# A graph layer on 100,000 nodes: update gate kept in PSUM, row blocks without overlap and a short last block

## What was changed

The update gate's sigmoid is written back over its own input in PSUM, and VectorE reads it there; the tile SZ is gone, and TensorE makes that gate last of the four. The variance operation on VectorE is gone: ScalarE's square root applies 1/C and epsilon by itself. Block starts lie 4096 apart; the last block has two chunks (2048 rows, with a small overlap) and four edge tiles in the gathers, statistics, scans and means. The gathers lose their bounds check. The calls in the steps of VectorE, ScalarE and TensorE stand in another order. One more group of steps is written out behind the loops.

```diff
-STRIDE = (NODES - ROWS) // (BLOCKS - 1)
+STRIDE = ROWS
+LAST_CHUNKS = 2
+LAST_GROUPS = GC * LAST_CHUNKS
+LAST_START = NODES - P * LAST_GROUPS
...
+        def chunks_of(i):
+            return LAST_CHUNKS if i.j is None and i.off == BLOCKS - 1 else CHUNKS
+
+        def tiles_of(b):
+            return LAST_TILES if b.j is None and b.off == BLOCKS - 1 else TILES
+
+        def halves_of(b):
+            return tiles_of(b) // TH
...
-                for t in range(TILES)[:FIRST] if part == 0 else range(TILES)[FIRST:]:
+                for t in range(tiles_of(b))[:FIRST] if part == 0 else range(tiles_of(b))[FIRST:]:
...
-                                                bass.IndirectOffsetOnAxis(GIDX[:, at:at + 1], 0),
-                                                bounds_check=bound, oob_is_err=False).then_inc(gathered[b.slot], 16)
+                                                bass.IndirectOffsetOnAxis(GIDX[:, at:at + 1], 0)).then_inc(gathered[b.slot], 16)
...
-            def variance(b):
-                after("stats_e", *(f"stats{c}" for c in range(CHUNKS)))
-                ts(VAR[:, :].rearrange("p (k w) -> p k w", w=2), SSQ, 1.0 / C, EPS, ALU.mult, ALU.add).then_inc(q["var_ready"], 1)
...
-                tt(ZH[c % 2][:, :], HT[c % 2][:, :], SZ[c % 2][:, :], ALU.mult)
+                tt(ZH[c % 2][:, :], HT[c % 2][:, :], GATE[:, 1, :], ALU.mult)
...
-                stt(ZN[c % 2][:, :], SZ[c % 2][:, :], 1.0, NN[c % 2][:, :], ALU.subtract, ALU.mult, reverse0=True)\
+                stt(ZN[c % 2][:, :], GATE[:, 1, :], 1.0, NN[c % 2][:, :], ALU.subtract, ALU.mult, reverse0=True)\
...
+                reset_n(i, 0)
+                input_n(i, 0)
                 if old:
                     add_x(p, 3)
+                keep_old(i, 0)
+                take_new(i, 0)
+                scan(i, 0)
+                scan(i, 1)
+                keep_h(i)
+                reset_n(i, 1)
                 if new:
                     edge_stats(n)
-                reset_n(i, 0)
-                input_n(i, 0)
-                scan(i, 0)
-                scan(i, 1)
-                keep_old(i, 0)
-                keep_h(i)
-                take_new(i, 0)
+                input_n(i, 1)
...
-                    act.wait_ge(q["var_ready"], b.times(1, 1))
-                    act_on(VAR[:, :], VAR[:, :], ACT.Sqrt).then_inc(q["sd_ready"], 1)
+                    act.wait_ge(q["edge_stats_done"], b.times(1, 1))
+                    act.wait_ge(q["row_stats_done"], b.times(CHUNKS, chunks_of(b)))
+                    act_on(SD[:, :].rearrange("p (k w) -> p k w", w=2), SSQ, ACT.Sqrt, scale=1.0 / C, bias=EPSC[:, 0:1])\
+                        .then_inc(q["sd_ready"], 1)
...
-                wait(act, q["y_ready"], i.times(CHUNKS, c - 1))
-                act_on(SZ[c % 2][:, :], GATE[:, 1, :], ACT.Sigmoid, bias=DB[:, 1:2]).then_inc(q["sig_z"], 1)
+
+            def gate_z(i, c):
+                if c >= chunks_of(i):
+                    return
+
+                act.wait_ge(q["gates_done"], i.times(4 * CHUNKS, 4 * c + 4))
+                act_on(GATE[:, 1, :], GATE[:, 1, :], ACT.Sigmoid, bias=DB[:, 1:2]).then_inc(q["sig_z"], 1)
...
-            def gates(i, c, which=(0, 1, 2, 3)):
+            def gates(i, c, which=(0, 2, 3, 1)):
...
-                    free = (q["sig_r"], q["sig_z"], q["t_u"], q["t_u"])[g]
+                    free = (q["sig_r"], q["y_ready"], q["t_u"], q["t_u"])[g]
```

More of the change, by code:

```diff
@@ L50 @@
 AR = 5
-PER_STEP = 20
+PER_STEP = 15
 assert LAST_TILES == TH
-assert STRIDE * (BLOCKS - 1) + ROWS == NODES and EDGES <= EDGES_PADDED
+assert LAST_START <= STRIDE * (BLOCKS - 1) < NODES and EDGES <= EDGES_PADDED
 ROW_PARTS = {"EW": ALL_TILES, "WIH2": 3 * C, "WHH2": 3 * C, "OW1": 3 * C, "OW2": 3 * C, "BIC": 3, "BHC": 3}
@@ L158, in gnn_kernel @@
         SR = [sb(f"SR{i}", [P, 512]) for i in range(2)]
-        SZ = [sb(f"SZ{i}", [P, 512]) for i in range(2)]
         T = sb("T", [P, 512])
@@ L167, in gnn_kernel @@
         SHIFT = sb("SHIFT", [P, GROUPS])
-        VAR = sb("VAR", [P, GROUPS + 2 * TILES])
+        SD = sb("SD", [P, GROUPS + 2 * TILES])
+        EPSC = sb("EPSC", [P, 1])
         RSTD = sb("RSTD", [P, GROUPS + 2 * TILES])
@@ L272, in gnn_kernel, with rows @@
         gathered = [q[f"gathered{k}"] for k in range(SLOTS)]
-        def rows(t, start):
-            return t[bass.ds(start, ROWS), :].rearrange("(p g) c -> p g c", p=P)
+        def rows(t, start, groups=GROUPS):
+            return t[bass.ds(start, P * groups), :].rearrange("(p g) c -> p g c", p=P)
+        def chunks_of(i):
[4 more added lines that the diff above has]
+            return tiles_of(b) // TH
         loads = [
@@ L348, in load_next @@
             def load_next(i):
-                then = i.next().times(STRIDE)
-                then = then if isinstance(then, int) else sp.snap(then)
-                sp.dma_start(X[1 - i.par][:, :, :], rows(x, then)).then_inc(x_loaded[1 - i.par], 16)
+                if chunks_of(i.next()) == CHUNKS:
+                    sp.dma_start(X[1 - i.par][:, :, :], rows(x, i.next().times(STRIDE))).then_inc(x_loaded[1 - i.par], 16)
+                else:
+                    sp.dma_start(X[1 - i.par][:, 0:LAST_GROUPS, :], rows(x, LAST_START, LAST_GROUPS)).then_inc(x_loaded[1 - i.par], 16)
                 load_attributes(i.next())
@@ L373, in step @@
                     load_segments(i.next())
-                sp.wait_ge(q["out_done"], i.times(CHUNKS, CHUNKS))
-                sp.dma_start(rows(out, here), OUT[:, :, :]).then_inc(stored[i.par], 16)
+                sp.wait_ge(q["out_done"], i.times(CHUNKS, chunks_of(i)))
+                if chunks_of(i) == CHUNKS:
+                    sp.dma_start(rows(out, i.times(STRIDE)), OUT[:, :, :]).then_inc(stored[i.par], 16)
+                else:
+                    sp.dma_start(rows(out, LAST_START, LAST_GROUPS), OUT[:, 0:LAST_GROUPS, :]).then_inc(stored[i.par], 16)
             load_attributes(At(None, 0))
@@ L405, in _ @@
             pool.memset(CARRY[:, :], 0.0)
+            pool.memset(EPSC[:, :], EPS)
             pool.memset(ONE[:, :], 1.0).then_inc(q["zeroed"], 1)
@@ L510, in edge_stats @@
             def edge_stats(b):
-                dve.wait_ge(gathered[b.slot], b.turn(16 * 2 * TILES))
-                for t in range(TILES):
+                dve.wait_ge(gathered[b.slot], b.turn(16 * 2 * TILES) - 16 * 2 * (TILES - tiles_of(b)))
+                for t in range(tiles_of(b)):
                     last = dve.bn_stats(STATS[:, PAIRS + t, :, :].rearrange("p w k -> p (w k)"),
                                         XG[b.slot][:, t, :, :].rearrange("p w c -> p c w"))
-                making("stats_e", last)
+                last.then_inc(q["edge_stats_done"], 1)
             def centre_edges(b):
-                after("stats_e")
+                dve.wait_ge(q["edge_stats_done"], b.times(1, 1))
                 wait(dve, q["h_kept"], b.times(1))
-                making("ec", tt(EC[:, :, :, :], XG[b.slot][:, :, :, :], spread(MEAN[:, PAIRS:, :], C), ALU.subtract))
+                t = slice(0, tiles_of(b))
+                making("ec", tt(EC[:, t, :, :], XG[b.slot][:, t, :, :], spread(MEAN[:, PAIRS:PAIRS + t.stop, :], C), ALU.subtract))
             def row_stats(b, c):
+                if c >= chunks_of(b):
+                    return
                 if c == 0:
@@ L530, in row_stats @@
                                         X[b.par][:, 2 * k:2 * k + 2, :].rearrange("p g c -> p c g"))
-                making(f"stats{c}", last)
-            def variance(b):
-                after("stats_e", *(f"stats{c}" for c in range(CHUNKS)))
-                ts(VAR[:, :].rearrange("p (k w) -> p k w", w=2), SSQ, 1.0 / C, EPS, ALU.mult, ALU.add).then_inc(q["var_ready"], 1)
+                last.then_inc(q["row_stats_done"], 1)
             def rstd(b):
@@ L539, in rstd @@
                 wait(dve, q["xn_scaled"], b.times(CHUNKS))
-                making("rstd", dve.reciprocal(RSTD[:, :], VAR[:, :]))
+                making("rstd", dve.reciprocal(RSTD[:, :], SD[:, :]))
             def shifts(b):
@@ L561, in weighted @@
                 wait(dve, q["vt_done"], b.times(2))
-                stt(V[:, :, :].rearrange("p t (w c) -> p t w c", w=2), EC[:, :, :, :], 0.0, spread(RW[:, :, :], C),
+                t = slice(0, tiles_of(b))
+                stt(V[:, t, :].rearrange("p t (w c) -> p t w c", w=2), EC[:, t, :, :], 0.0, spread(RW[:, t, :], C),
                     ALU.max, ALU.mult).then_inc(q["norm_done"], 1)
             def keep_h(b):
-                stt(HO[b.par][:, :, 0:C], EC[:, :, 0, :], 0.0,
-                    spread(RSTD[:, E0:E1].rearrange("p (t w) -> p t w", w=2)[:, :, 0], C), ALU.max, ALU.mult)\
+                t = slice(0, tiles_of(b))
+                stt(HO[b.par][:, t, 0:C], EC[:, t, 0, :], 0.0,
+                    spread(RSTD[:, E0:E1].rearrange("p (t w) -> p t w", w=2)[:, t, 0], C), ALU.max, ALU.mult)\
                     .then_inc(q["h_kept"], 1)
             def reset_n(i, c):
```

(147 more changed lines are left out.)

18 lines of the change are left out of this document (12 added, 6 removed).

## The computation

```python
h = jnp.maximum(_layernorm(x, axis=-1), 0.0)
# in the layer (N = 100000, E = 25000, C = 64), with x = h:
m = x @ weight[0]
ea = (edge_attr[:, :3] @ W_e + b_e) * ew
h = jnp.concatenate([m[dst] * ew, m[src] * ew, ea], axis=-1) @ W_pre + b_pre
# per dst: mean, min, max, std of h over the edges, each scaled by 1, amp(deg), amp*att
out = jnp.concatenate([m, o_id, o_amp, o_att], axis=-1) @ W_post + b_post
gi = out @ W_ih.T + b_ih
gh = x @ W_hh.T + b_hh
r = jax.nn.sigmoid(i_r + h_r)
z = jax.nn.sigmoid(i_z + h_z)
n = jnp.tanh(i_n + r * h_n)
result = x_in + (1.0 - z) * n + z * x
```

## Where the time went without the edit

| what | before |
|---|---|
| median of 3 runs | 1010.22 us (1008.71 to 1012.56) |
| the profiled execution: time, span | 1008.81 us, 1007.1 us |
| granted TensorE clock, mean | 0.973 |
| busy share PE, DVE, ACT, POOL | 83%, 88%, 78%, 70% |
| DVE: longest wait for a gather, ahead of the edge statistics of block 1 | 12.6 us |
| last update on DVE of the rows (OUT) ends at | 977.2 us |
| last DVE operation of the edges (RES) starts at | 987.1 us |

### Profiler output for the unedited kernel

How to read it: one execution, slowest core, us unless ns; L and a number is a source line. 1 busy time by engine, 2 the same in 40 slices (tenths; PEclk the granted TensorE clock), 3 DMA queues, 4 the chain that set the end, 5 groups by cost and what they waited for, 6 DMA issues and landing times. The chain is left out here.

```text
span 1007.1 us, 15054 instructions
## 1 busy us (share of the span) xinstructions
PE 832.4 (83%) x3848; PEld 526.4 (52%) x3848; DVE 886.7 (88%) x1820; ACT 789.3 (78%) x1629; POOL 709.0 (70%) x611
## 2 busy tenths in 40 slices
PE   1167899889989989989979989989889899898970
PEld 1034555655655655555555565555565465565650
DVE  4759899989989989999899899899899899898871
ACT  1178789889889879888878878978978978888950
POOL 5777057787877877777777787777787777773214
PEclk9989999999999999999999999999999999999996
DMA  4243334344253253253253434344425325335110
GB/s 130 75 135 129 112 112 149 105 139 156 83 169 128 82 181 117 94 170 118 89 176 117 142 122 125 121 137 141 157 83 171 126 87 181 119 83 171 59 46 35
DMA packets 46143, 122.65 MB, mean 122 GB/s; under 512 B 14866, under 2 KB 17880, under 8 KB 39694
## 3 DMA queue, kind: packets, MB, share of 16 engines
q1 hardware_dynamic: 27022, 103.87, 29.8%
q0 software_dynamic: 19072, 18.33, 7.5%
HBM read 83.02 MB, written 40.37 MB: 123 GB/s over the span
## 5 line engine op out<-in xcount | busy, mean ns | idle before, releaser
L425 POOL DMA_INDIRECT XG<-in_x,GIDX x400 | 484.4, 1211 | 166.5 <-issue 118.5
L1109 PE MATMUL GATE<-HT,DW 128*128 128x512 f32 x800 | 380.4, 608 | 43.5 <-DVE U L582 28.8
L431 POOL DMA_INDIRECT out<-RES,FIRST_SIDX x196 | 220.6, 1125 | 113.0 <-issue 58.8
L920 ACT ACTIVATE XN<-X,SHIFT,RSTD 128x64 f32<-128x64 f32 x800 | 275.2, 431 | 0.6
L1109 PEld LDWEIGHTS GATE<-HT,DW 128*128 128x128 f32 x800 | 142.4, 192 | 209.7 <-issue 150.1
L1145 PE MATMUL EP<-ROWP,MST 128*128 128x128 f32 x392 | 85.0, 302 | 32.0 <-DVE MX L618 31.6
L920 ACT ACTIVATE NN<-U,DB 128x512 f32<-128x512 f32 x100 | 71.9, 719 | 39.0 <-DVE U L582 39.0
L1164 PE MATMUL EP<-SW,HOT 128*128 128x256 f32 x392 | 100.6, 379 | 0.0
L529 DVE BATCH_NORM_STATS2 STATS<-X 128x6 f32<-128x128 f32 x400 | 85.7, 284 | 10.9 <-DMA X<-in_x 9.4
L1145 PEld LDWEIGHTS EP<-ROWP,MST 128*128 128x128 f32 x392 | 66.5, 213 | 37.0 <-issue 37.0
L1100 PE MATMUL TIN<-ID,XN 128*128 128x128 f32 x400 | 64.3, 284 | 23.6 <-ACT XN L920 23.5
(11 more groups left out here) (170 smaller groups left out, 1380.9 us busy)
## 6 DMA issues: line engine op xcount, KB each, us to landing
SEG<-seg_rows SPq DMA_DIRECT2D x25, 1536.0 KB
X<-in_x SPq DMA_DIRECT2D x25, 1024.0 KB, 7.5
out<-OUT SPq DMA_DIRECT2D x25, 1024.0 KB, 5.1
XG<-in_x,GIDX POOLq DMA_INDIRECT x400
parked<-RES SPq DMA_DIRECT2D x25, 256.0 KB
out<-RES,FIRST_SIDX POOLq DMA_INDIRECT x196
ATT<-attr_rows SPq DMA_DIRECT2D x75, 30.0 KB
attr_rows<-X SPq DMA_DIRECT2D x1, 750.0 KB
```

Source lines behind the costliest of these rows:

```text
L425: pool.indirect_dma_start(XG[b.slot][:, t, w, :], None, x, bass.IndirectOffsetOnAxis(GIDX[:, at:at + 1], 0), bounds_check=bound, oob_is_er ...
L431: pool.indirect_dma_start(out, bass.IndirectOffsetOnAxis(index[:, at + t:at + t + 1], 0), results[:, t, :], None, bounds_check=bound, oob_ ...
L920: return act.activation(out_, in_, func, **kw)
L1109: mm(GATE[:, g, :], DW[:, g, :], HT[c % 2][:, :], start=True, stop=True).then_inc(q["gates_done"], 1)
```

## Measured

The edit saved 2.8% of the run time.

| what | after |
|---|---|
| median (4 runs) | 982.15 us (980.25 to 984.72) |
| the kernel before beside it (4 runs) | 1010.52 us |
| ratio, 95% interval | 0.972 [0.9691, 0.975] |
| span of the profiled execution | 980.3 us |
| mean granted TensorE clock | 0.982 |

What follows compares the result with a forecast made beforehand. The prediction took VectorE and GpSimd, both nearly full, to bound the kernel. From 1010 us it took 12 us for the last block and 12 us for the other 24 steps, giving 986 us, range 970 to 1003 us.

Steps and rivals of the forecast that it cites:

- short last block: Last block with two of four chunks: some 15 us leave VectorE's queue, counted as 12 us saved.
- the other 24 steps: All steps but the last block's: 0.5 us saved per step, 12 us in all.
- some 15 us off VectorE's queue: Last block and its preparation: chunk operations 7 us, scans 2.5, means and variances 1.5, statistics 3.4, about 1 more.
- the last edge chain: End of the last block on VectorE: this chain stays, so 12 us are counted where some 15 leave the queue.
- the final scatters: Kernel's end: twelve scatters still follow the last store unshortened, at 1.27 us each.
- Gathers without the check might cost the same: GpSimd's gathers: dropping the bounds check may leave their cost unchanged.
- GpSimd's 35.9 us a block were to hold the period: GpSimd's gathers and scatters per block keep the period, about 36.7 us, from falling far; a block's lead softens that.
- The 12.6 us wait ahead of block 1: VectorE's wait for gathers before block 1: should partly vanish because the edge statistics stand later.
- The variance operation (0.4 us): VectorE in the other 24 steps: this operation goes, 0.4 us saved in each.
- two reads of z from PSUM: Two VectorE operations read z from PSUM: put at up to 0.3 us of cost per step.
- The strongest way to slower: z's longer life in one PSUM bank and new order: +1 us waiting per step, +24 us, about 1022 us; slower 0.06.

## Looking back

### Why the prediction was right, and which of its steps were not

The forecast was 986 us in a range of 970 to 1003: 12 us from the short last block and 12 us from the other 24 steps. Measured were 982.15 us against 1010.52 us, ratio 0.972 [0.9691, 0.975].

**The main cause is double.** About half of the gain is the last block: with the last block made whole again in the kernel after, the time rose from 982.15 to 996.83 us, by 14.7 us. The other half, 14.0 us, is in the main that VectorE no longer waits for gathers that arrive late. In the kernel before, only the removal of the gathers' bounds check gave 995.59 us against 1010.84 us, while VectorE's waits for gathers fell from 31.5 to 15.2 us. In the kernel after they are 1.6 us, all ahead of block 0, and with the check put back there 2.9 us, at 983.22 us. So the rest of the change removes them too; which part of it does was not tried apart.

**The last block was mis-sized, 12 us for 14.7.** The forecast counted some 15 us off VectorE's queue and kept back 3 us because the last edge chain stays. Measured between a whole and a short last block, VectorE has 12.9 us less work in the last step and the step is 12.3 us shorter (33.4 and 21.1 us between the last two stores). In the step ahead it has 3.2 us less work, but the step is only 0.6 us shorter (35.2 and 34.6 us). The forecast had the final scatters follow the last store as before, and there a gain was missed: from the last store on the kernel takes 27.8 instead of 29.7 us. With half the rows that store lands sooner, and the scatters start 3.4 us after its issue and no longer 4.6 us; they now wait for VectorE's results, and no longer for the store. So the total came near by terms that partly made up for each other.

**The 24 steps were right in sum (12.2 us up to the next-to-last store) and wrong in parts.**

- Gathers without the check might cost the same: this step failed. The check's own price is about 0.05 us a gather (the shortest took 0.99 us with it and 0.94 us without). Alone in the kernel before, its removal took the mean gather of the whole run from 1.21 to 1.06 us, as fewer of them were long (over 1.06 us: 91 of 336 instead of 161 of 337, from 100 us on).
- GpSimd's 35.9 us a block were to hold the period: GpSimd was rightly named as the second limit, but the bound moved, to 32.7 us a block, below VectorE's 34.1 us of busy time. Even so the sixteen looped steps got shorter by only 0.5 us each, from 37.0 to 36.5 us.
- The 12.6 us wait ahead of block 1 was to vanish in part. The wait did, wholly, and so did the 16.0 us of later ones. But at block 1 the time did not go with it: the second block's store was issued at 134.7 us before and at 135.3 us after, with 7.0 us of waiting for ScalarE's first gate in its place, and 3.7 us for rows instead of 2.7 us.
- The variance operation (0.4 us) went from VectorE and was counted as gain, and two reads of z from PSUM as a cost of up to 0.3 us a step. The reads cost nothing (677 against 679 ns, and 684 against 685 ns). But new order, z in PSUM, no variance operation and block starts 4096 apart are together no gain once the gathers are in time: the kernel before without the check and with four straight steps took 991.34 us, the kernel after with a whole last block 996.83 us. Looped steps average 36.1 us in the first and 36.5 us in the second. Which of the four costs it was not tried apart; the trace has VectorE waiting 5.1 us in 400 for ScalarE's squares, which the old order did not.
- The forecast had no term for the loops. A loop return costs VectorE up to 3.0 us before the next operation, and the change writes four more steps straight. Of the 12.2 us, 5.7 us lie in these four steps, 0.6 us of them through the short last block. Alone in the kernel before the straight steps were worth nothing (1009.43 us), as VectorE's waits for gathers grew from 31.5 to 34.4 us. Together with the missing check they were worth 3.3 to 4.3 us more. So the sum of 12 us for the 24 steps came out partly by luck: a term that was left out stood in for gains that did not come.

**The strongest way to slower** was a longer life of z in its one bank and a new order that add 1 us of waiting per step. At most in a mild form it is there: order, z in PSUM, variance operation and block starts together cost 4.6 to 5.5 us, of 24 feared. How near the order is to that edge shows another run: with the check back, moving only the edge statistics to the head of the step made 983.2 us into 1028.2 us, with VectorE idle 1.5 us in a usual step for the reset gate of the second row chunk, and with 13.3 us more of waiting for gathers, nearly all of it ahead of block 1, where the new place of the statistics had ended that wait.

**The gains do not add.** In the kernel before the missing check is worth 15.2 us, in the kernel after with the check back it is worth 1.1 us (983.22 against 982.15, inside the noise): there VectorE's waits for gathers are small with and without it. A path that starts at the kernel before gives -15.2 (check), -4.3 (straight tail), +5.5 (order, z in PSUM, variance, block starts), -14.7 us (short last block). Taken in another order the shares would be others.

What could not be settled: which part of the change makes a checked gather shorter (1.09 us in the kernel after with the check back, 1.23 us in the kernel before). It is not the place of the edge statistics, as with them back at the head of the step it took 1.08 us. In the kernel before every long gather ran beside an operation of VectorE that reads two tiles from SBUF; z in PSUM takes two such operations away, and the new order moves the others. Neither was tried alone. An estimate from these runs is that the kernel before with the check gone, the straight tail and the short last block alone would take 991.3 - 14.7 = 977 us; it was not run, and takes it that the short last block is worth the same there.

### What to carry to other kernels

Where two engines are both over 90% full, count each one's demand for a block with its issue gaps: here 35.9 us on one against 34.5 us busy on the other, so that a little off the gathers' cost freed the period until the other engine set it. A saving on one of them is refilled by waits for the other (the straight tail, 1.4 us alone and 4.3 us with the check gone), so try the cheap cure of the second limit first and by itself. Cut a ragged last block to its real size; its latency is not hidden by a next one.

### What the runs showed of the hardware

The bounds check of an indirect gather is not free. The shortest was 0.99 us with it and 0.94 us without, and in the kernel after the mean was 1.09 us with it and 1.03 us without. In the kernel before the mean fell by 0.15 us a gather, more than the check's own price, as fewer gathers were long.

A gather was long beside some operations of VectorE. In the kernel before, from 100 us on, 161 of 337 gathers took over 1.06 us. All of them ran beside an operation of VectorE that reads two tiles from SBUF; the 82 that ran beside none took 1.00 us on average, and none over 1.06 us. Not every gather beside such an operation was long. Two gathers and what VectorE did meanwhile, first statistics of one tile, then a subtraction of two:

```profile
575.28 1.00 POOL L425 DMA_INDIRECT XG<-in_x,GIDX  x1 [0.30 <-issue]
575.47 1.66 DVE L513 BATCH_NORM_STATS2 STATS<-XG 128x6 f32<-128x128 f32 x8 [2.06 <-DMA XG<-in_x,GIDX]
585.45 2.04 POOL L425 DMA_INDIRECT XG<-in_x,GIDX  x1 [0.30 <-issue]
585.39 1.22 DVE L521 TENSOR_TENSOR EC<-XG,STATS 128x1024 f32<-128x1024 f32 x1
```

A loop return stopped VectorE for 2.7 to 3.0 us in the kernel before and for 1.9 to 2.2 us in the kernel after. Timeline of VectorE in the kernel before, at the start of a pass of its loop:

```profile
649.46 0.69 DVE L603 TENSOR_TENSOR OUT<-X,TOUT 128x512 f32<-128x512 f32 x1 [3.04 <-issue]
```

The Trainium skill (Runtime: NRT & Kernel Launch, section Instruction fetch mechanics) says that a taken branch to a target outside the small window of fetched instructions has to fetch it before work goes on. The trace agrees in that idle time which nothing but issue ends stands at each pass of the loop, and in one such stop fewer (three instead of four) in each kernel whose last four steps stand behind the loop; that it is a fetch, no run here shows.

A sigmoid from PSUM back into PSUM was shorter than one into SBUF. Lines of ScalarE, first the kernel before and then the kernel after:

```profile
L920 ACT ACTIVATE SZ<-GATE,DB 128x512 f32<-128x512 f32 x100 | 68.7, 687 | 5.9 <-PE GATE L1109 5.9
```

```profile
L953 ACT ACTIVATE GATE<-GATE,DB 128x512 f32<-128x512 f32 x98 | 63.3, 646 | 10.1 <-PE GATE L1171 9.5
```

The Trainium skill (ScalarE: Activation LUTs, section Step-by-step: what each stage is for) calls PSUM the quicker of the two targets for ScalarE, and the rows agree by 41 ns; the other sigmoid, which writes SBUF in both kernels, took 681 ns in both. VectorE's two readers of z took as long from PSUM as from SBUF: 677 against 679 ns and 684 against 685 ns between 500 and 900 us.
